# Router work at other steps of the attention loop: the choice in step 4, the exponentials in step 5, the places and the slot table's scatter in step 6

**Profile.** How to read it: one execution, slowest core, us unless ns; L and a number is a source line. 1 busy time by engine, 2 the same in 40 slices (tenths; PEclk the granted TensorE clock), 3 DMA queues, 4 the chain that set the end, 5 groups by cost and what they waited for, 6 DMA issues and landing times.

```text
span 2272.2 us, 57754 instructions
## 1 busy us (share of the span) xinstructions
PE 2194.3 (97%) x21238; PEld 1944.2 (86%) x21238; DVE 1579.7 (70%) x4181; ACT 1491.5 (66%) x4300; POOL 1347.2 (59%) x2053
## 2 busy tenths in 40 slices
PE   5999999999999999999999999989999999999998
PEld 4888888888888888888888888878898989889897
DVE  4788778887788878877888778775555555554543
ACT  2788777877777777877787777784444444444442
POOL 5456655665566665565566556566565656565654
PEclk9999999999999999999999999999999999999999
DMA  5555755665565575575565556557565656555562
GB/s 165 127 135 127 155 131 134 143 136 141 137 149 124 132 153 136 124 155 135 133 147 132 137 133 151 121 162 233 160 208 156 206 164 201 169 188 179 174 195 48
DMA packets 341257, 342.98 MB, mean 151 GB/s; under 512 B 168725, under 2 KB 235331, under 8 KB 338928
## 3 DMA queue, kind: packets, MB, share of 16 engines
q1 hardware_dynamic: 309232, 288.97, 46.5%
q0 software_dynamic: 31744, 50.32, 11.7%
HBM read 158.77 MB, written 88.23 MB: 109 GB/s over the span
## 4 chain that ended last, share of the span: by engine, by line
PE 73%; SPq 7%; ACT 5%; DVE 4%; DMA 4%; issue 4%; POOL 3%; POOLq 0%; DVEq 0%; ACTq 0%
PE p_proj L332 13%; PE p_score L562 10%; PE p_turn L562 10%; PE p_turn L421 8%; PE p_proj L594 8%; SPq L1457 6%; PE p_proj L342 6%; PE p_score L407 5%; PE p_att L442 4%; PE p_att L585 3%; DVE prob L979 2%; ACT prob L696 2%; PE p_misc L539 2%; DMA ks<-ks 2%; DVE xt L893 1%
## 5 line engine op out<-in xcount | busy, mean ns | idle before, releaser
L979 DVE CUSTOM_DVE_ANT_0 prob<-p_score,mask 128x384 f32<-128x384 f32 x768 | 576.6, 830 | 141.3 <-PE p_score L407 140.4
L696 ACT ACTIVATE prob<-prob,neg_max 128x384 f32<-128x384 f32 (+1 forms) x1024 | 595.0, 582 | 16.6
L421 PE MATMUL p_turn<-ident,prob 128*128 128x128 f32 x2816 | 427.0, 276 | 3.9 <-ACT prob L696 3.9
L332 PE MATMUL p_proj<-xt,wt 128*128 128x256 f32 x3072 | 395.9, 284 | 9.0 <-DVE xt L893 7.0
L332 PEld LDWEIGHTS p_proj<-xt,wt 128*128 128x128 f32 x3072 | 386.2, 191 | 16.6 <-issue 16.6
L407 PE MATMUL p_score<-ks,qn 96*128 96x384 f32 (+1 forms) x1024 | 342.3, 390 | 26.4 <-DVE row_max L979 16.9
L421 PEld LDWEIGHTS p_turn<-ident,prob 128*128 128x128 f32 x2816 | 328.7, 140 | 37.2 <-issue 14.1
L710 ACT ACTIVATE probT<-p_turn 128x512 f32<-128x512 f32 x448 | 262.6, 586 | 139.7 <-PE p_turn L421 139.2
L1248 POOL CAST stage<-stage 128x256 fp32r<-128x256 f32 x256 | 103.7, 405 | 281.4 <-ACT stage L665 279.0
L407 PEld LDWEIGHTS p_score<-ks,qn 96*128 96x128 f32 x1024 | 169.6, 190 | 91.0 <-DVE row_max L979 68.7
L806 ACT ACTIVATE hparts<-hid 128x256 fp32r<-128x256 f32 x128 | 53.5, 418 | 260.6 <-DVE hid L1094 260.6
(11 more groups left out here) (163 smaller groups left out, 4174.8 us busy)
## 6 DMA issues: line engine op xcount, KB each, us to landing
q_land<-stage SPq DMA_DIRECT2D x512, 64.0 KB, 2.1
ks<-stage SPq DMA_DIRECT2D x512, 64.0 KB, 2.1
wraw_first<-in_L_ffn_w_gate SPq DMA_DIRECT2D x32, 1024.0 KB, 9.2
res<-in_L_attn_x SPq DMA_DIRECT2D x64, 256.0 KB, 3.3
out_x<-res SPq DMA_DIRECT2D x64, 256.0 KB, 3.2
xn_rows<-xn SPq DMA_DIRECT2D x64, 256.0 KB, 3.1
q_land<-q_land SPq DMA_DIRECT2D x32, 512.0 KB, 4.3
ks<-ks SPq DMA_DIRECT2D x32, 512.0 KB, 4.7
```

Source lines behind the costliest of these rows:

```text
L332: m = e.matmul(p_proj[:, r, 0:QT], wt[:, which, a, k, f * P:(f + 1) * P], xt[:, b, k, :], start=i == 0, stop=i == 3 * KT - 1)
L421: m = e.transpose(p_turn[:, n % 2, g * P:(g + 1) * P], prob[:, (s * QH + g) % SR, jj * P:(jj + 1) * P], ident[:])
L696: a = e.activation(prob[:, slot, 0:wd], prob[:, slot, 0:wd], ACT.Exp, bias=neg_max[:, par, T, g:g + 1], scale=SCALE, accum_out=row_sum[:, ...
L979: e.tensor_tensor_reduce(prob[:, slot, 0:CH * wd].rearrange("p (t c) -> p c t", c=CH), p_score[:, g % 2, 0:CH * wd].rearrange("p (c t) -> ...
```

**Old kernel.**

- median of 3 runs: 2278.45 us (2278.09 to 2283.06)
- profiled execution's own time: 2273.96 us
- its span: 2272.2 us
- granted TensorE clock, mean: 0.995
- TensorE busy: 2194.3 us (97%)
- TensorE weight load: 1944.2 us (86%)
- VectorE: 1579.7 us (70%)
- ScalarE: 1491.5 us (66%)
- GpSimd: 1347.2 us (59%)

**Reference program.**

```python
xt = xn.reshape(T, H)
logits = xt @ w_router
probs = softmax(logits)
top1 = argmax(probs)                      # the choice
gate = probs[arange(T), top1]             # needs the exponentials
onehot = one_hot(top1, E)
pos = cumsum(onehot, axis=0)[arange(T), top1] - 1   # the place in the expert
accepted = pos < C
slot = where(accepted, top1 * C + pos, E * C)
buf = zeros((E * C + 1, H)).at[slot].set(xt)
# per expert: y = (silu(buf @ w_gate) * (buf @ w_up)) @ w_down
# out = x + attention(xn) + xt + y[slot] * gate
```

**Patch.** The choice (`choose`, VectorE) is called in step 4 in place of 2, the exponentials of the logits (`router_exp`, ScalarE) in step 5 in place of 2, the places (`place`, TensorE and VectorE) and the scatter of the slot table (`scatter_slots`, GpSimd) in step 6 in place of 4. Four waits for the shared bank are changed to match.

```diff
--- before.py
+++ after.py
@@ -347,6 +347,8 @@
                 w.wait_ge(s_rsplit, 2)
                 w.wait_ge(s_xhi, TPQ * (q + 1))
                 w.wait_ge(s_xlo, TPQ * (q + 1))
+                if q:
+                    w.wait_ge(s_route, ROUTE * (q - 1) + R_POS + TPQ - 1)
                 if q >= 2:
                     w.wait_ge(s_add, 2 * (q - 2) + 1)
                 for i in range(2 * KT):
@@ -368,7 +370,7 @@
                 new = q % 2
                 w.wait_ge(s_route, ROUTE * q + R_HOT + TPQ - 1)
                 if q:
-                    w.wait_ge(s_frow, q)
+                    w.wait_ge(s_add, 2 * q - 1)
                 for t in range(TPQ):
                     terms = ([(ones_bf, seen[:, 1 - new, :])] if q else []) + \
                         [(ones_bf, onehot[:, u, :]) for u in range(t)] + [(tri, onehot[:, t, :])]
@@ -450,9 +452,8 @@
                 h = s // 4
                 w.wait_ge(s_frow, q + 1)
                 w.wait_ge(s_pick, 1)
-                if T < 4:
+                if T >= 4:
                     w.wait_ge(s_route, ROUTE * min(q + 1, NQ - 1) + R_POS + TPQ - 1)
-                else:
                     w.wait_ge(s_logT, min(q + 2, NQ - 1) + 1)
                     w.wait_ge(s_add, 2 * q + 1)
                 w.wait_ge(s_block, h + 1)
@@ -498,7 +499,7 @@
                     route_turn(q + 1)
                 if T == 3 and q < NQ:
                     far_sums_turn(q)
-                if T == 4 and ahead:
+                if T == 6 and ahead:
                     place(q + 1)
                 turn_probs(s, 0)
                 if more:
@@ -719,7 +720,7 @@
                 ahead, more = q + 1 < NQ, s + 1 < NS
                 if T == 7 and q + 2 < NQ:
                     x_hi((q + 2) * TPQ)
-                if T == 2 and ahead:
+                if T == 5 and ahead:
                     router_exp(q + 1)
                 if T < 4 and ahead:
                     stage_out(q + 1, T // 2, 2 * (T % 2))
@@ -1017,13 +1018,13 @@
                     far_weigh(s - 2)
                 if T == 7 and q + 2 < NQ:
                     x_lo((q + 2) * TPQ)
-                if T == 2 and ahead:
+                if T == 4 and ahead:
                     choose(q + 1)
                 if T in (5, 6) and ahead:
                     v_add(q + 1, T - 5)
                 if T == 1 and ahead:
                     logits(q + 1)
-                if T == 4 and ahead:
+                if T == 6 and ahead:
                     place(q + 1)
                 if more:
                     masked(s + 1, 2)
```

**Estimate beforehand.** TensorE was taken to bound the attention part. Only step 6 cost: at most 30 x 0.67 = 20 us, two thirds taken, 13 us, all else zero; 2278.5 + 13 = 2291.5 us, range 2276 to 2301.

**Outcome.** The kernel now needs 5.0% more time.

The kernel after took 2392.36 us (median of 4 runs, 2385.68 to 2397.89), the kernel before 2278.27 us (4 runs): a ratio of 1.0503 (95% interval 1.0491 to 1.0515), 114 us slower. The range forecast ended 23 us above the time before.

A forecast was written before the change was run, and what follows sets the result against it.

The forecast's parts named there:

- a longer step 6 alone: Step 6, where the places take VectorE 1.27 us: the only cost counted, 13 us over the run.
- two steps: Choice in step 4 priced like the places it replaces, zero; places in step 6 priced at 1.27 us.
- the choice in step 4: VectorE in step 4: the choice replaces the places at about the same time, counted zero.
- the places in step 6: VectorE, ahead of step 6's last two maskings: 1.27 us, leaving ScalarE 0.77 us behind and x's low half 0.67 us late.
- the right chain: Steps 6 to 7: places delay the row maximum, ScalarE's exponentials, the next x, then TensorE; 0.67 us a block.
- the prediction's own formula: Delay per block, 1.27 us less 0.50 and 0.10 us of room, times 30 blocks: at most 20 us.
- the cut to two thirds: Before step 0's projections: some blocks wait for the keys' transfer and hide part, so 20 us becomes 13 us.
- the wait at which the delay was to show: TensorE's wait before step 0's projections, in 30 blocks of 31: to take the 0.67 us delay in full.
- Taking the choice out of step 2: VectorE in step 2: the choice sat in a gap left by TensorE's projections, so removing it shortens nothing; zero.
- The scatter's move: GpSimd, step 4 to step 6: moves into idle time, no cost counted.
- The exponentials in step 5: ScalarE: 1 us of exponentials goes from step 2 to step 5, idle in both; counted zero.

**Why the prediction was wrong: an instruction's time moved with its place.**

The forecast was 13 us slower, from a longer step 6 alone; the measured change is 114 us slower. The direction was right and the size wrong by a factor of almost nine, because two steps priced VectorE's instructions by what they had taken at their old place.

**The main cause.** About half of the loss, 58 us of 114, is the choice in step 4. The prediction said that the choice there replaces the places, about the same VectorE time, so zero. In step 4 GpSimd computes its block of far values and copies the queries, and VectorE's one-hot waits until GpSimd lets go: 1257 ns on average in place of 237 (75.2 us in all against 12.0), 2.74 us in the worst one shown. This is shown twice. With the choice and its exponentials back in step 2 the kernel took 2332.7 us in place of 2392.4. With the choice left in step 4 and only the one-hot's form changed, to one that also writes its sum, the one-hot took 244 ns and the kernel 2329.5 us; a wait of TensorE's weight loads for GpSimd's copies (31.4 us after the change, none before) went with it, though GpSimd's work had not changed. The Trainium skill, "SBUF — State Buffer", section "Who interferes with whom", says that VectorE and GpSimd share one SBUF port pair, which an operation such as `tensor_scalar` takes in its two-port mode, so that the later engine is blocked fully, and that the form that writes its accumulator does not take it. By that rule the trace agrees: 1257 and 244 ns for the two forms at the same place, and the maskings, with one input in PSUM, at 828 ns against 830 before.

TensorE's clock probably has a part in these 58 us. In a step 4 in which TensorE had been busy for only 1.05 and 1.42 us of two windows of 2 us, the granted clock then stood at 0.50 (1.2 of 2.4 GHz) in the next window, in V's projection. Its matmuls took 31.5 us more over the run; with either repair of the one-hot they are back at 186 us, and the mean clock of the profiled runs is up from 0.976 to 0.990 or 0.991. How much of the 31.5 us is in the loss, and how much TensorE would have had as slack, was not measured.

**The second cause** is the places in step 6, 46 us (with the choice back in step 2, moving VectorE's part of them behind the last two maskings took the kernel from 2332.7 to 2286.0 us, each timed beside the kernel before on its own chip, 2.0% by the ratios). The clock may have a part here too: the matmuls that project queries and keys took 9 us less in all in that run. Here the prediction named the right chain: the places delay the last row maximum, ScalarE's exponentials, the next x and TensorE's work in step 7. Its term was mis-sized: 1.27 us for the places was their time in step 4, and they took 2.20 us in step 6, where the two `seen` sums met GpSimd's copies (874 and 518 ns in place of 170 and 188). Put into the prediction's own formula, 30 x (2.20 - 0.50 - 0.10) gives 48 us, which is near the 46 measured without the cut to two thirds for blocks that wait for the keys. That agreement is not a proof of the path. The run that moved the places took away both their place in VectorE's order and the wait of the sums, and how the 46 us divide stays open: with the two sums alone computed in step 2, the time fell by only 6 us, as two other operations of the places then waited in their stead. And the wait at which the delay was to show, that of the projections for x's low half, stayed at 4.5 us against 5.6; the time went into waits ahead of it, of scores for row maxima (TensorE's weight loads 86.3 us against 62.6, its matmuls 66.1 against 14.3, of which the choice in step 4 caused a part) and of turned probabilities for exponentials.

**What held.** Taking the choice out of step 2 gave nothing back: after the change VectorE waits there 1.44 us for scores in the block looked at, where it had waited 0.17; and with the one-hot's form changed, the kernel with the choice in step 4 was only 3 us faster than the one with the choice in step 2 (2329.5 against 2332.7). The scatter's move was counted zero, and moved alone it took 2280.2 us against 2278.7 (ratio 1.0006). In company it was not free: put back among GpSimd's copies, the rest as after the change, it brought the kernel from 2392.4 to 2350.9 us, since it broke the train of copies that the one-hot waits for.

**What is left.** With the choice in step 2 and the places at the end of step 6 the kernel is still 0.46% (10 us) slower than before; no run isolated that. The exponentials in step 5 were never moved apart from the choice, but the kernel that kept them there and only changed the one-hot's form was as fast as the one that moved both back, so they cost little if anything.

**What to carry to other kernels.**

When an instruction moves, its duration does not move with it: look at what GpSimd does at the new place before taking a VectorE time from the old one, above all for a `tensor_scalar` (237 to 1257 ns here), a cast (the choice's, of two elements a partition, 170 to 345 ns), or an operation with two SBUF inputs (`seen`, 170 to 874 ns). Ask next what stands behind it in VectorE's order. With the scatter moved alone, xn of the layer norm, which stands behind the maskings, took 26 us more over the run and cost nothing, while 63 us of waiting ahead of maskings that feed TensorE cost 58 us, and the places, 2.20 us a block ahead of such maskings, 46 us. Where such an instruction can't be moved, a form that keeps off the shared ports can be as good as moving it: here it gave 62 us against 58.

**What the runs showed of the hardware that was not expected.**

A VectorE operation did not wait for one GpSimd instruction only. The 2.74 us one-hot outlasted the block of far values (1.03 us) and most of four casts that followed without a gap (2.27 us); with two indirect transfers among the casts the mean fell from 1257 to 822 ns. A blocked instruction is shown as busy for all of its wait, so VectorE's busy time rose by 92 us with no work added. And taking one such instruction away handed its wait to the next: from the one-hot to xn (785 to 1334 ns), and from the `seen` sums to two operations of two elements a partition (169 and 161 ns to 549 and 458).
